# Mamba scans in rows of 1024 and 642 columns over two pairs of PSUM banks, with the kept states as a leading column

## The chip, the cores and the metric

The kernel runs as one launch on the 8 cores of one Trainium2 chip. Two cores share a batch element: both compute the whole of it up to the last attention block, where each takes half of the rows. Everything is fp32. The metric is the device time of the slowest core in microseconds (us); a time for the kernel is the median of its runs.

## The reference, cut to what matters

Four blocks follow one another on x (4, 512, 256) with a context (4, 64, 192): a cross-attention block, a transformer block, four Mamba layers, and a last transformer block. The change is in the Mamba layers alone:

```python
h = concat([p, x], axis=1)                     # 64 + 512 = 576 rows, 256 wide
for l in range(4):
    xi, z = split(rmsnorm(h) @ in_proj.T, 2)   # 512 channels each
    xi = silu(causal_conv4(xi))
    dt, Bm, Cm = split(xi @ x_proj.T, [16, 32])
    dt = softplus(dt @ dt_proj.T + b)
    dA  = exp(dt[..., None] * -exp(A_log))     # 512 channels x 16 states
    dBu = dt[..., None] * Bm[:, :, None, :] * xi[..., None]
    # over the 576 rows, per channel and state:
    #   s = dA * s + dBu ;   y += s * Cm
    h = h + ((y + xi * D) * silu(z)) @ out_proj.T
```

## The kernel before, in words

Feature-major layout: channels on the 128 partitions (512 channels are NE = 4 blocks, numbered e), rows of the sequence along the columns. The 576 rows are cut into a chunk of 256 and a chunk of 320 columns (CHUNKS). A layer and a chunk make an item g; items 0, 2, 4, 6 have 256 columns, items 1, 3, 5, 7 have 320 and continue the recurrence of the item before. An item has 16 states n, and an item and a state make a step.

One step runs over all engines:

- ScalarE (ACT) makes the decays, `decay` (L1943): exp(dt * rate), one activation per block e, into a PSUM bank of the ring DECAY. LOOK = 2 puts these two blocks ahead of the rest of ACT's program.
- GpSimd (POOL) makes the inputs, `state_input` (L2325): u times a row of B, all four blocks in one instruction, into one of DB = 3 buffers db, two steps ahead.
- VectorE (DVE) runs the recurrence, `scan` (L2237), into one of HH = 4 buffers hh. In an item of 256 columns two blocks are one scan (512 columns; the first decay of a row is forced to zero by the large value FORGET in dt, so that the second block starts anew). In an item of 320 columns each block is a scan of its own, which starts from the pointer operand kept[:, n, e].
- ACT copies the last column of the four blocks into kept (`keep`, L1980), in items of 256 columns.
- TensorE (PE) turns the states (`turn`, L1854 and L1856) into a bank of the ring TURNS, 128 rows of the sequence at a time (t = 0, 1; the last 64 rows of two states together, t = 2).
- The product with C and the sum over states: DVE does it in one instruction (`add`, L2255), or ACT scales (`scaled`, L1971) and POOL adds (`add` under gpsimd, L2344), as `by_pool` decides with POOL_STATES: all t = 0 are DVE's, and of t = 1 the states in POOL_STATES are POOL's, the others DVE's.

DECAY is banks 0, 1, 2 (one each), TURNS banks 3 and 4, SIDES banks 5, 6, 7. SIDES serves the side work: while item g is scanned, item g-1 is finished (back turn, gate, output product, h) and item g+1 is prepared (norm, input product, convolution, tanh, dt, softplus, gate). SideBanks gives a job the bank whose job began longest ago, and PE waits until that one was read.

The order is written by hand. Every engine walks the same 16 x 4 slots q = NE * n + e of an item; tables of slots (IN, IN_OUT, CONV, TANH, XI, Z, ZS and so on) say where a piece of side work stands. TURN_AT and ADD_AT put turns and sums at slots of the following steps. Item 0 is prepared alone, with the TURNS banks lent to SIDES; item 7 is finished alone, with the DECAY banks lent. SyncE (SP) issues the DMAs: the weights of the next layer wait for the last input product of item g+1 (Z[3]), and ACT's `tap` (L2077), in slots 1 to 20 of an odd item, waits for their landing.

## Time and profile before

| | us |
|---|---|
| median of 3 runs (1174.12, 1175.6, 1205.6) | 1175.6 |
| the profiled execution | 1154.6 |
| span of its slowest core, core 0 (all cores 1140.7 to 1152.5) | 1152.5 |
| Mamba items, first scan (435.8) to last scan (1009.3) | 573.5 |
| granted TensorE clock, mean of the span | 0.913 of full speed |

The profile is of one execution, on its slowest core. Its own time is 1.8% under the median of the three timed runs, so the sum of the prediction is made in its microseconds and the difference is then taken from the median. Engine names: PE is TensorE's matmuls, PEld its weight loads, DVE VectorE, ACT ScalarE, POOL GpSimd, SP SyncE. Busy time counts what overlaps once. Instructions of DVE and ACT that follow one another overlap a little, so that n of them take less than n times the duration of one.

### The profile page before, as it was taken

Reading aid. Unit: us, or ns where it says so; the run is one execution under the profiler, and the core shown is the slowest. Engines: PE = TensorE matmul, PEld = TensorE weight load, DVE = VectorE, ACT = ScalarE, POOL = GpSimd, SP = SyncE. Lnnn points to the kernel's source line nnn. Section 1 sums busy time; section 2 is a strip of 40 time slices with the busy share of each in tenths; the row PEclk is TensorE's granted clock in tenths of the full one; section 3 lists DMA queues with packets and bytes.
Section 4 is the critical chain, followed back from the end, with each engine's and each line's share of the span. In section 5 each row is a group of like instructions: output and inputs, shape, how many; then the busy total and the mean of one; then the engine's idle time right before and its main releaser. Section 6 shows DMA issues by size and latency. Waiting matters only on the chain. (4 is left out here: it accounts for less than half of the span.)

```text
span 1152.5 us, 13888 instructions; the slowest of 8 cores (1140.7 to 1152.5 us)
## 1 busy us (share of the span) xinstructions
PE 919.1 (80%) x4468; PEld 615.5 (53%) x4468; DVE 731.1 (63%) x1125; ACT 652.8 (57%) x1452; POOL 598.1 (52%) x400
## 2 busy tenths in 40 slices
PE   7889989988689476878888787887877874777867
PEld 4444445544444154566665665666656663555445
DVE  3411077851632018799877998779997799936641
ACT  1242344422311258978778887788887865624622
POOL 0200044420200009989978998889988898812410
PEclk9999999999899776989789898998989988888979
DMA  9402000000000301020110201102011011030000
GB/s 299 150 1 109 1 1 2 1 1 1 1 0 1 102 22 52 25 96 24 38 56 24 97 24 38 56 25 97 24 38 55 25 46 41 1 119 1 1 1 9
DMA packets 22103, 49.00 MB, mean 43 GB/s; under 512 B 2064, under 2 KB 18960, under 8 KB 20496
## 3 DMA queue, kind: packets, MB, share of 16 engines
q1 hardware_dynamic: 22032, 48.13, 12.7%
q8 instruction: 36, 0.59, 0.2%
q14 instruction: 35, 0.29, 0.1%
HBM read 47.71 MB, written 0.41 MB: 42 GB/s over the span
## 5 line engine op out<-in xcount | busy, mean ns | idle before, releaser
L2325 POOL TENSOR_TENSOR m_db<-m_u,m_bb 128x1024 f32<-128x1024 f32 (+1 forms) x128 | 335.8, 2631 | 6.7 <-DVE m_hh L2237 6.4
L1856 PE MATMUL psum<-cst,m_hh 128*128 128x128 f32 (+1 forms) x1152 | 183.0, 302 | 106.3 <-DVE m_hh L2237 68.3
L1943 ACT ACTIVATE psum<-m_dt,m_am 128x256 f32<-128x256 f32 (+1 forms) x512 | 244.4, 495 | 39.6 <-DVE m_hh L2237 36.7
L1856 PEld LDWEIGHTS psum<-cst,m_hh 128*128 128x128 f32 (+1 forms) x1152 | 140.9, 150 | 150.7 <-DVE m_hh L2237 85.3
L2237 DVE TENSOR_TENSOR_SCAN m_hh<-psum,m_kept,m_db 128x320 f32<-128x320 f32 x256 | 212.1, 866 | 13.4 <-ACT psum L1943 13.1
L2344 POOL TENSOR_TENSOR m_y_pool<-m_y_pool,m_ys 128x512 f32<-128x512 f32 x116 | 147.4, 1272 | 64.7 <-ACT m_ys L1971 64.2
L2237 DVE TENSOR_TENSOR_SCAN m_hh<-psum,m_db 128x512 f32<-128x512 f32 x128 | 151.9, 1210 | 26.1 <-ACT psum L1943 18.6
L837 POOL TENSOR_SCALAR a_pr<-a_pr,a_ri 128x512 f32<-128x512 f32 x64 | 43.7, 696 | 157.3 <-DVE a_ri L646 157.3
L2255 DVE SCALAR_TENSOR_TENSOR m_yt<-psum,m_bc,m_yt 128x512 f32<-128x512 f32 x144 | 105.4, 732 | 14.2 <-PE psum L1856 12.8
L1971 ACT ACTIVATE m_ys<-psum,m_bc 128x512 f32<-128x512 f32 x116 | 78.4, 675 | 26.6 <-PE psum L1854 21.8
L1712 PE MATMUL psum<-m_xn,k_shared 128*128 128x256 f32 (+1 forms) x256 | 84.1, 479 | 3.4 <-DVE m_xn L2195 3.1
L636 DVE TENSOR_REDUCE a_mx<-psum 128x2 f32<-128x1024 f32 x32 | 38.9, 1219 | 62.9 <-PE psum L586 62.9
L687 ACT ACTIVATE a_pr<-psum,a_mx 128x512 f32<-128x512 f32 x64 | 43.4, 684 | 54.0 <-DVE a_mx L636 54.0
L1712 PEld LDWEIGHTS psum<-m_xn,k_shared 128*128 128x128 f32 x256 | 56.5, 233 | 21.0 <-issue 7.1
L1738 PE MATMUL psum<-k_shared 128*128 128x256 f32 (+1 forms) x256 | 66.9, 406 | 0.0
L1738 PEld LDWEIGHTS psum<-k_shared 128*128 128x128 f32 x256 | 47.1, 189 | 12.4 <-issue 0.5
L428 DVE SCALAR_TENSOR_TENSOR h<-psum,a_v,h 128x512 f32<-128x512 f32 x8 | 6.0, 750 | 66.5 <-PE psum L325 60.4
L596 PEld LDWEIGHTS psum<-cst,a_pr 128*128 128x128 f32 x256 | 27.1, 141 | 32.0 <-DVE a_slots L669 16.1
L669 DVE COPY a_slots<-psum 128x512 f32<-128x512 f32 x64 | 40.5, 674 | 1.7 <-PE psum L596 1.7
L1171 ACT ACTIVATE a_slots<-psum 128x512 f32<-128x512 f32 x32 | 19.1, 597 | 39.4 <-PE psum L325 22.6
L596 PE MATMUL psum<-cst,a_pr 128*128 128x128 f32 x256 | 37.7, 280 | 4.6 <-POOL a_pr L837 3.8
L2408 POOL MEMSET m_consts<- 128x1 f32 x1 | 0.1, 99 | 78.9 <-POOLq L281 78.9
(302 smaller groups left out, 1599.9 us busy)
## 6 DMA issues: line engine op xcount, KB each, us to landing
m_bb<-b_rows SPq DMA_DIRECT2D x16, 640.0 KB, 3.9
m_bb<-b_rows SPq DMA_DIRECT2D x16, 512.0 KB, 3.7
k_shared<-w_in SPq DMA_DIRECT2D x4, 1376.0 KB, 6.4
a_w1a<-w1a_in SPq DMA_DIRECT2D x1, 4096.0 KB, 31.8
a_region<-w1b_in SPq DMA_DIRECT2D x1, 3072.0 KB, 12.0
a_slots<-w1b_in SPq DMA_DIRECT2D x1, 2048.0 KB, 14.6
...
```

The lines of the kernel that those rows point to most:

```text
L596: mm = nc.tensor.transpose(b[:, kt * P:(kt + 1) * P], self.pr[:, u % 6, kt * P:(kt + 1) * P], ident)
L687: nc.scalar.activation(self.pr[:, u % 6, :], self.full(f"{name} s {u}"), ACT.Exp, bias=self.nm[:, u % 8:u % 8 + 1], accum_out=self.smh[:, ...
L837: nc.gpsimd.tensor_scalar(self.pr[:, u % 6, :], self.pr[:, u % 6, :], self.rih[:, u % 8:u % 8 + 1], 1.0, ALU.mult, ALU.mult)\
L1712: mm = nc.tensor.matmul(full(job)[0:m, 0:w], lhs, rhs, start=k == 0, stop=k == n - 1)
L1738: mm = nc.tensor.matmul(full(f"{g} conv {e}")[:, 0:w], taps[:, layer_of(g) % 2, e, k, :], xc[:, g % NI, e, k:k + w], start=k == 0, stop=k ...
L1856: mm = nc.tensor.transpose(rows, state[:, tile(g, t)], ident)
L1943: nc.scalar.activation(decays(g, n, e), dt[:, g % 2, e, 0:w], ACT.Exp, scale=am[:, layer_of(g) % 2, e * DS + n:e * DS + n + 1])\
L1971: nc.scalar.activation(dst, full(f"{g} ht {n} {t}"), ACT.Identity, scale=bc[:, g % 2, t, at:at + 1], bias=0.0)\
L2237: nc.vector.tensor_tensor_scan(part(hh, (DS * g + n) % HH, w, es[0], es[-1] + 1), bank(DECAY[k % len(DECAY)])[:, 0:len(es) * w], part(db, ...
L2255: nc.vector.scalar_tensor_tensor(y, full(f"{g} ht {n} {t}")[0:r, :], c, y, ALU.mult, ALU.add)\
L2325: nc.gpsimd.tensor_tensor(part(db, (DS * g + n) % DB, w, 0, NE).rearrange("p (e w) -> p e w", e=NE), us[:, g % 2, :, 0:w], bb[:, at % 2, n ...
L2344: nc.gpsimd.tensor_tensor(y, y, ys[:, ring_of[g, n, t] % YS, :], ALU.add)\
```

## The change

- DECAY becomes two pairs of banks, (0, 1) and (2, 3). TURNS move to banks 4 and 5, SIDES shrink to banks 6 and 7.
- A scan of a 256-column item covers all four blocks: 1024 columns over a pair of banks, one instruction in place of two. It stands at slot e = 0 of its step.
- A 320-column item has rows of 321: a leading column with decay exp(FORGET * negative) = 0 and the kept state as its input. Two blocks are one scan of 642 columns, from 0.0, two instructions in place of four. The scan writes the kept state into the leading column and goes on from it. FORGET is written once into dt[:, 1, :, 0:1].
- ACT gets `seed`, one activation of 128x4 per step of an odd item, that copies kept into the leading columns of db. It stands ahead of the step's decay of block 0.
- A decay waits for the scan two back in the ring, which was three back before.
- POOL_STATES of the 256-column items lose states 5 and 10: DVE adds them for t = 1, and ACT's scaling and POOL's sum go.
- The tables of side work move by a slot in places; Z[3] goes from 58 to 59.

```diff
-            dt = sb("dt", [P, 2, NE, WC])
+            dt = sb("dt", [P, 2, NE, WC + 1])
...
-            db = sb("db", [P, DB, NE * WC])
+            db = sb("db", [P, DB, NE * (WC + 1)])
...
-            hh = sb("hh", [P, HH, NE * WC])
+            hh = sb("hh", [P, HH, NE * (WC + 1)])
...
-            DECAY, TURNS, SIDES = (0, 1, 2), (3, 4), (5, 6, 7)
+            DECAY, TURNS, SIDES = ((0, 1), (2, 3)), (4, 5), (6, 7)
...
-            POOL_STATES = ((1, 2, 3, 4, 5, 6, 7, 8, 9, 10, 11, 12, 13, 14),
+            POOL_STATES = ((1, 2, 3, 4, 6, 7, 8, 9, 11, 12, 13, 14),
...
-            CONV = (30, 33, 35, 38)
+            CONV = (31, 33, 36, 38)
...
-            Z = (53, 54, 57, 58)
+            Z = (53, 55, 58, 59)
...
-                     for es in (((0, 1), (2, 3)) if g % NI == 0 else ((0,), (1,), (2,), (3,)))]
+                     for es in (((0, 1, 2, 3),) if g % NI == 0 else ((0, 1), (2, 3)))]
...
+            def seeded(g):
+
+                return 1 if g % NI else 0
+
+            def row(g):
+
+                return width(g) + seeded(g)
+
+            def rows_in(buffer, depth, g, n):
+
+                return buffer[:, (DS * g + n) % depth, 0:NE * row(g)].rearrange("p (e w) -> p e w", e=NE)
+
+            def part(buffer, depth, g, n):
+
+                return rows_in(buffer, depth, g, n)[:, :, seeded(g):row(g)]
...
             def decays(g, n, e):
...
-                k, w = scan_of[g, n, e], width(g)
-                at = w * (e - scans[k][2][0])
-                return bank(DECAY[k % len(DECAY)])[:, at:at + w]
...
+                k = scan_of[g, n, e]
+                at = DECAY[k % len(DECAY)][0] * BANK + (e - scans[k][2][0]) * row(g)
+                return psum[:, at:at + row(g)]
...
-                        nc.scalar.activation(decays(g, n, e), dt[:, g % 2, e, 0:w], ACT.Exp,
+                        if seeded(g) and e == 0:
+                            seed(g, n)
+                        nc.scalar.activation(decays(g, n, e), dt[:, g % 2, e, 0:row(g)], ACT.Exp,
...
+                    def seed(g, n):
+
+                        i, m = divmod(DS * g + n - DB, DS)
+                        act.wait_ge(dve_done, pr.dve.at(f"{i} scan {m} {NE - 1}"))
+                        act.wait_ge(act_done, pr.act.at(f"{g - 1} keep {n}"))
+                        nc.scalar.activation(rows_in(db, DB, g, n)[:, :, 0:1], kept[:, n, :].unsqueeze(2), ACT.Copy)\
+                            .then_inc(act_done, pr.act.step())
...
-                        if e != es[SCAN_AT * (len(es) - 1)]:
+                        if e != es[0 if len(es) == NE else -1]:
                             return
...
-                        nc.vector.tensor_tensor_scan(part(hh, (DS * g + n) % HH, w, es[0], es[-1] + 1),
-                                                     bank(DECAY[k % len(DECAY)])[:, 0:len(es) * w],
-                                                     part(db, (DS * g + n) % DB, w, es[0], es[-1] + 1),
-                                                     kept[:, n, e:e + 1] if g % NI else 0.0, ALU.mult, ALU.add)\
+                        nc.vector.tensor_tensor_scan(scan_part(hh, HH, g, n, es), scan_decays(g, n, e), scan_part(db, DB, g, n, es),
+                                                     0.0, ALU.mult, ALU.add)\
...
-                        nc.gpsimd.tensor_tensor(part(db, (DS * g + n) % DB, w, 0, NE).rearrange("p (e w) -> p e w", e=NE), us[:, g % 2, :, 0:w],
+                        nc.gpsimd.tensor_tensor(part(db, DB, g, n), us[:, g % 2, :, 0:w],
...
+                    nc.gpsimd.memset(dt[:, 1, :, 0:1], FORGET).then_inc(pool_done, pr.pool.step("always anew"))
```

In the orders that follow, the scan is printed as SCALAR_TENSOR_TENSOR with the output m_hh, the sum has the output m_yt, and the line numbers of the changed kernel are its own (the scan is L2267 there, the sum L2283, the decay L1965, the seed L2010, the turns L1877).

VectorE in item 0, states 1 to 7, before:

```order
L2237 SCALAR_TENSOR_TENSOR m_hh<-psum,m_db 128x512 x2
L2255 SCALAR_TENSOR_TENSOR m_yt<-psum,m_bc,m_yt 128x512
L2237 SCALAR_TENSOR_TENSOR m_hh<-psum,m_db 128x512 x2
L2255 SCALAR_TENSOR_TENSOR m_yt<-psum,m_bc,m_yt 128x512
L2237 SCALAR_TENSOR_TENSOR m_hh<-psum,m_db 128x512
L2195 SCALAR_TENSOR_TENSOR m_xn<-h,m_va,psum 128x320 x2
L2237 SCALAR_TENSOR_TENSOR m_hh<-psum,m_db 128x512
L2255 SCALAR_TENSOR_TENSOR m_yt<-psum,m_bc,m_yt 128x512
L2237 SCALAR_TENSOR_TENSOR m_hh<-psum,m_db 128x512 x2
L2255 SCALAR_TENSOR_TENSOR m_yt<-psum,m_bc,m_yt 128x512
L2237 SCALAR_TENSOR_TENSOR m_hh<-psum,m_db 128x512 x2
L2255 SCALAR_TENSOR_TENSOR m_yt<-psum,m_bc,m_yt 128x512
```

The same place after:

```order
L2267 SCALAR_TENSOR_TENSOR m_hh<-psum,m_db 128x1024 x3
L2283 SCALAR_TENSOR_TENSOR m_yt<-psum,m_bc,m_yt 128x512
L2267 SCALAR_TENSOR_TENSOR m_hh<-psum,m_db 128x1024
L2283 SCALAR_TENSOR_TENSOR m_yt<-psum,m_bc,m_yt 128x512
L2267 SCALAR_TENSOR_TENSOR m_hh<-psum,m_db 128x1024
L2283 SCALAR_TENSOR_TENSOR m_yt<-psum,m_bc,m_yt 128x512
L2267 SCALAR_TENSOR_TENSOR m_hh<-psum,m_db 128x1024
L2283 SCALAR_TENSOR_TENSOR m_yt<-psum,m_bc,m_yt 128x512
L2225 SCALAR_TENSOR_TENSOR m_xn<-h,m_va,psum 128x320
L2267 SCALAR_TENSOR_TENSOR m_hh<-psum,m_db 128x1024
L2225 SCALAR_TENSOR_TENSOR m_xn<-h,m_va,psum 128x320
L2283 SCALAR_TENSOR_TENSOR m_yt<-psum,m_bc,m_yt 128x512 x2
```

Two scans of 512 columns became one of 1024, which stands ahead of the sum of the state before it instead of around it; the pair of sums in one row is state 5 with its second sum on VectorE.

ScalarE in item 1, around its states 2 to 4 (m_skips and k_shared are the taps of the next layer), before:

```order
L2077 ACTIVATE k_shared<-cst,m_va 128x128
L1943 ACTIVATE psum<-m_dt,m_am 128x320
L2077 ACTIVATE k_shared<-cst,m_va 128x128
L1943 ACTIVATE psum<-m_dt,m_am 128x320
L1971 ACTIVATE m_y_pool<-psum,m_bc 128x512
L2077 ACTIVATE m_skips<-cst,m_va 128x128
L1943 ACTIVATE psum<-m_dt,m_am 128x320
L1971 ACTIVATE m_y_pool<-psum,m_bc 128x512
L2077 ACTIVATE k_shared<-cst,m_va 128x128
L1943 ACTIVATE psum<-m_dt,m_am 128x320
L2077 ACTIVATE k_shared<-cst,m_va 128x128
L1943 ACTIVATE psum<-m_dt,m_am 128x320
```

The same place after:

```order
L1965 ACTIVATE psum<-m_dt,m_am 128x321
L2107 ACTIVATE k_shared<-cst,m_va 128x128
L2010 ACTIVATE m_db<-m_kept 128x4
L1965 ACTIVATE psum<-m_dt,m_am 128x321
L2107 ACTIVATE k_shared<-cst,m_va 128x128
L1965 ACTIVATE psum<-m_dt,m_am 128x321
L1993 ACTIVATE m_y_pool<-psum,m_bc 128x512
L2107 ACTIVATE m_skips<-cst,m_va 128x128
L1965 ACTIVATE psum<-m_dt,m_am 128x321
L1993 ACTIVATE m_y_pool<-psum,m_bc 128x512
L2107 ACTIVATE k_shared<-cst,m_va 128x128
L1965 ACTIVATE psum<-m_dt,m_am 128x321
```

The decays keep their places among the taps and gain one column each; the copy from m_kept into m_db is new, once a step.

TensorE in item 0, input products (L1712, after L1733) and convolution (L1738, after L1759) of item 1 between turns of the states, before:

```order
L1856 MATMUL psum<-cst,m_hh 128x128 x8
L1712 MATMUL psum<-m_xn,k_shared 128x320 x2
L1738 MATMUL psum<-k_shared 128x320 x4
L1856 MATMUL psum<-cst,m_hh 128x128 x8
L1738 MATMUL psum<-k_shared 128x320 x6
L1856 MATMUL psum<-cst,m_hh 128x128 x8
L1738 MATMUL psum<-k_shared 128x320 x6
L1856 MATMUL psum<-cst,m_hh 128x128 x8
```

The same place after:

```order
L1733 MATMUL psum<-m_xn,k_shared 128x320 x4
L1877 MATMUL psum<-cst,m_hh 128x128 x4
L1733 MATMUL psum<-m_xn,k_shared 128x320 x2
L1877 MATMUL psum<-cst,m_hh 128x128 x4
L1733 MATMUL psum<-m_xn,k_shared 128x320 x2
L1759 MATMUL psum<-k_shared 128x320 x2
L1877 MATMUL psum<-cst,m_hh 128x128 x4
L1759 MATMUL psum<-k_shared 128x320 x2
L1877 MATMUL psum<-cst,m_hh 128x128 x4
L1759 MATMUL psum<-k_shared 128x320 x4
L1877 MATMUL psum<-cst,m_hh 128x128 x4
L1759 MATMUL psum<-k_shared 128x320 x2
```

Some of the products stand a slot later, and with that between the two turns of a state (x4 each), where before they stood behind both (x8).

## Rows read from the trace of the kernel before

**Rows 1.** The page's first part: busy time, share of the span, instructions.
```profile
PE 919.1 (80%) x4468; PEld 615.5 (53%) x4468; DVE 731.1 (63%) x1125; ACT 652.8 (57%) x1452; POOL 598.1 (52%) x400
```

**Rows 2.** Windows by item: items 0, 4, 5, 6 and 7.
```profile
core 0: us, PE busy (x) PEld busy (x) DVE busy (x) ACT busy (x) POOL busy (x), PEclk, DMA share, GB/s
435.80:494.37 58.57, 44.73 (x209) 32.54 (x209) 51.05 (x60) 52.28 (x122) 55.81 (x31) 0.85 0.15 44
...
715.76:784.69 68.93, 58.15 (x285) 42.65 (x285) 54.89 (x69) 54.10 (x124) 58.84 (x34) 0.90 0.16 50
784.69:859.90 75.21, 60.99 (x346) 49.23 (x346) 69.16 (x103) 62.85 (x136) 66.41 (x35) 0.89 0.13 46
859.90:928.29 68.39, 54.88 (x285) 40.40 (x285) 54.73 (x69) 54.22 (x126) 58.49 (x34) 0.94 0.14 44
928.29:1009.30 81.01, 53.54 (x301) 42.76 (x301) 76.94 (x103) 48.28 (x98) 69.24 (x34) 0.82 0.07 23
```

**Rows 3.** Windows of item 5 (320 columns), two steps each.
```profile
784.69:792.20 7.51, 4.75 (x23) 4.34 (x24) 7.51 (x12) 5.29 (x14) 7.51 (x5) 0.68 0.32 134
792.20:801.70 9.50, 9.31 (x62) 8.26 (x61) 9.01 (x16) 8.41 (x22) 7.67 (x3) 0.89 0.21 69
801.70:812.00 10.30, 7.36 (x47) 5.88 (x45) 9.46 (x15) 9.48 (x22) 7.50 (x4) 1.00 0.01 2
812.00:821.75 9.75, 7.80 (x46) 6.44 (x46) 8.79 (x13) 8.95 (x18) 9.03 (x6) 1.00 0.19 68
821.75:829.90 8.15, 8.15 (x51) 7.02 (x50) 8.15 (x14) 5.89 (x13) 7.80 (x5) 1.00 0.00 0
829.90:839.80 9.90, 7.61 (x46) 4.96 (x44) 8.99 (x15) 7.93 (x18) 8.47 (x5) 1.00 0.02 4
839.80:851.00 11.20, 8.96 (x38) 6.79 (x39) 8.36 (x14) 9.93 (x18) 9.59 (x7) 0.60 0.14 47
851.00:859.90 8.90, 7.05 (x41) 5.55 (x40) 8.90 (x16) 6.97 (x16) 8.84 (x6) 0.93 0.17 59
```

**Rows 4.** Who waited for whom over the eight items: total us, times, longest.
```profile
ACT psum L1943 <- DVE m_hh L2237: 36.7, 61, 9.8
DVE m_hh L2237 <- ACT psum L1943: 31.7, 18, 3.4
```

**Rows 5.** Groups by line and shape, 435 to 1010 us: busy, mean ns, idle before.
```profile
L2237 DVE TENSOR_TENSOR_SCAN m_hh<-psum,m_kept,m_db 128x320 f32<-128x320 f32 x256 | 212.1, 866 | 13.4 <-ACT psum L1943 13.1
L2325 POOL TENSOR_TENSOR m_db<-m_u,m_bb 128x1280 f32<-128x1280 f32 x64 | 185.3, 2902 | 3.3 <-DVE m_hh L2237 3.0
...
L2237 DVE TENSOR_TENSOR_SCAN m_hh<-psum,m_db 128x512 f32<-128x512 f32 x128 | 151.9, 1210 | 26.1 <-ACT psum L1943 18.6 <-POOL m_db L2325 7.4
L2325 POOL TENSOR_TENSOR m_db<-m_u,m_bb 128x1024 f32<-128x1024 f32 x64 | 150.6, 2359 | 3.5 <-DVE m_hh L2237 3.5
L2344 POOL TENSOR_TENSOR m_y_pool<-m_y_pool,m_ys 128x512 f32<-128x512 f32 x115 | 146.1, 1272 | 60.9 <-ACT m_ys L1971 60.4
...
L2255 DVE SCALAR_TENSOR_TENSOR m_yt<-psum,m_bc,m_yt 128x512 f32<-128x512 f32 x142 | 103.9, 731 | 12.9 <-PE psum L1856 11.6
L1971 ACT ACTIVATE m_ys<-psum,m_bc 128x512 f32<-128x512 f32 x115 | 77.7, 675 | 22.3 <-PE psum L1854 17.4 <-PE psum L1856 4.8
...
L1738 PE MATMUL psum<-k_shared 128*128 128x320 f32 x128 | 36.5, 432 | 0.0
...
L1980 ACT ACTIVATE m_kept<-m_hh 128x4 f32<-128x4 f32 x64 | 12.5, 195 | 0.0
```

**Rows 6.** Timeline of DVE, scans in a row: start, us, engine, line.
```profile
672.12 3.20 DVE L2237 TENSOR_TENSOR_SCAN m_hh<-psum,m_kept,m_db 128x320 f32<-128x320 f32 x4
...
779.46 2.33 DVE L2237 TENSOR_TENSOR_SCAN m_hh<-psum,m_db 128x512 f32<-128x512 f32 x2
```

**Rows 7.** Timeline of ACT: the first tap of item 5, and keep.
```profile
787.98 0.40 ACT L2077 ACTIVATE m_skips<-cst,m_va 128x128 f32<-128x128 f32 x1 [1.90 <-DMA m_va<-v_in]
...
788.74 0.19 ACT L1980 ACTIVATE m_kept<-m_hh 128x4 f32<-128x4 f32 x1
788.84 0.38 ACT L2077 ACTIVATE k_shared<-cst,m_va 128x128 f32<-128x128 f32 x1
```

More of the change, by code:

```diff
@@ L1851, in turn @@
                             for e in range(NE):
-                                rows, state = s[half * r:(half + 1) * r, e * P:(e + 1) * P], part(hh, (DS * g + m) % HH, width(g), e)
+                                rows, state = s[half * r:(half + 1) * r, e * P:(e + 1) * P], part(hh, HH, g, m)[:, e, :]
                                 if half:
@@ L1931, in decay @@
                         g, n, e = units[u]
-                        w = width(g)
                         if n == 0:
@@ L1979, in keep @@
                         act.wait_ge(dve_done, pr.dve.at(f"{g} scan {n} {NE - 1}"))
[L1980 to L1981 removed]
+                        nc.scalar.activation(kept[:, n, :].unsqueeze(2), rows_in(hh, HH, g, n)[:, :, row(g) - 1:row(g)], ACT.Copy)\
                             .then_inc(act_done, pr.act.step(f"{g} keep {n}"))
+                    def seed(g, n):
[4 more added lines that the diff above has]
+                            .then_inc(act_done, pr.act.step())
                     def side(q, post, pre):
```

51 lines of the change are left out of this document (26 added, 25 removed).

## The prediction

> **What bounds the kernel now.** The page's first part comes first: over the whole span no engine is full, TensorE is at 80% and VectorE at 63% [rows 1]. That mean mixes stages, so the second view is the windows by item. The reader is to see two kinds of item. In an item of 320 columns VectorE is busy 69.2 of 75.2 us (92%), GpSimd 66.4 (88%), ScalarE 62.9 (84%), TensorE 61.0. In an item of 256 columns nobody is above 86%: of 68.9 us GpSimd has 58.8, TensorE 58.2, VectorE 54.9, ScalarE 54.1. Item 7, with the closing work on it, is VectorE's: 76.9 of 81.0 [rows 2].
>
> The third view is item 5 by two steps. The bound moves within the item: VectorE and GpSimd are both full at the start and the end, ScalarE is level with VectorE in the third and fourth window (9.48 against 9.46, 8.95 against 8.79), TensorE shows full in the fifth, ScalarE has 9.9 of 11.2 in the seventh, where softplus and two table loads stand [rows 3]. The fourth view is the waits between the two engines that share the ring of decays: ScalarE waited 36.7 us for a bank that a scan still read (9.8 of it once), VectorE 31.7 us for decays, in 18 long waits [rows 4]. So VectorE is first among near equals, and what it gives up is quickly met by the next engine.
>
> **The scans.** The trace has no scan of 1024 or 642 columns. It has 128x320 at 866 ns and 128x512 at 1210 ns [rows 5]. The line through both gives 344 / 192 = 1.79 ns per column, hence 2.13 us for 1024 and 1.44 us for 642. But the short form reads its start from kept and may carry more fixed cost than the long one, so the slope is a lower end. The upper end charges all of the long form to its columns: 1210 / 512 = 2.36 ns, hence 2.42 and 1.52 us. I take the middle, 2.08 ns: 1210 + 512 x 2.08 = 2.27 us, and 1210 + 130 x 2.08 = 1.48 us.
>
> The Trainium skill ("DVE: opcode table, instruction layouts, handler registers and perf-mode slots", Datapath and trigger behaviour) says that the built-in scan runs at half throughput, and "VectorE: DVE Perf Modes" (Specifications) gives a clock of 0.96 GHz: an estimate of 2.08 ns per column. By that rule the sum is the one below; by the slope of the two forms alone, 1.79 ns, each odd item would give another 1.2 us of VectorE and each even item 2.2.
>
> What follows one another overlaps. Four scans of 320 took 3.20 us in a row, 0.09 less per joint than four times 866; two of 512 took 2.33 [rows 6]. Per step of an odd item VectorE now has 3.20, then 2 x 1.48 - 0.08 = 2.88: 0.32 less, 5.1 us per item (4.0 to 6.2 by the ends). Per step of an even item 2.33 against 2.27: 0.06 less, 1.0 us per item (from 1.4 more to 3.2 less).
>
> **The two sums.** States 5 and 10 of each even item: VectorE gets 2 x 0.73 = 1.5 us, ScalarE loses 2 x 0.675 = 1.35, GpSimd 2 x 1.27 = 2.5 [rows 5]. VectorE's even item comes out 0.5 us up.
>
> **The seed.** 16 activations of 128x4 per odd item. The nearest row is keep, the same shape: 195 ns each [rows 5], but the next activation starts 0.10 us after it [rows 7]. So 1.6 to 3.1 us more of ScalarE per odd item; I take 1.6, since the shape and the overlap are those of the row. It stands in ScalarE's order ahead of the decay of block 0; its wait on the scan three steps back is weaker than the decay's own on the step before. One more column per decay is 64 columns per item, under 0.1 us.
>
> **What of this reaches the end: odd items 1, 3, 5.** VectorE's relief per window of two steps is 0.64 us, ScalarE's burden 0.2, and a window can't fall under its next engine [rows 3]. First window: GpSimd is full, nothing. Second: 9.50 with TensorE at 9.31, nothing. Third: ScalarE 9.5 + 0.2 of 10.3, 0.3. Fourth: ScalarE and GpSimd at 9.0, 0.3. Fifth: VectorE full, GpSimd 7.8, TensorE shown full, 0.2. Sixth: VectorE 9.0, ScalarE 7.9, GpSimd 8.5 of 9.9, nearly the whole, 0.6. Seventh: ScalarE's, 0.1. Eighth: GpSimd 8.84 of 8.90, 0.1. Sum 1.6 us, three times 4.8. The ends are the whole 6.2 each, and 1 us of loss each if ScalarE takes the seeds at full length where it leads.
>
> **Item 7.** ScalarE has only 48.3 of 81.0 [rows 2], so little stands behind VectorE except GpSimd's 69.2. I take 4.0 of the 5.1 (1 to 6.2).
>
> **Even items 0, 2, 4, 6.** Two things pull against each other. The two sums take 2.5 us from the busiest engine and 1.35 from ScalarE, but at two states only. The scan of 1024 columns starts once all four decays are there, where the first of two scans started after two; during softplus nothing of the step can be scanned. And the sum of the state before now stands behind the whole scan, so the turn, which needs the bank that this sum reads, starts up to 0.73 us after the scan's end, where it started at the end. GpSimd works two steps ahead, which covers both as long as a step takes 3.6 us (2.36 + 1.27 [rows 5]). If the cover is gone it is 0.7 us a step where VectorE and TensorE lead. I take 0.5 us of gain per item, 2.0 in all (gain 2.5 each, which is all that GpSimd loses, to a loss of 1.5 each).
>
> **TensorE's order and the two side banks.** In some states input products or half a convolution now stand between the two turns. That is two matmuls of 432 ns [rows 5], 0.9 us for the second turn, in three or four states of an item, on an engine that in those windows is itself full; side jobs wait for one of two banks where they had three, and item 0's preparation has four where it had five. Behind a waiting side product all of TensorE's turns queue, behind these ScalarE's scaling, and behind that GpSimd's sums. The tables leave one slot between the reader and the next writer. I take 0.3 us per item, 2.0 with the preparation (none to 8, 1 us an item). The weights' DMA waits for Z[3], a slot later; ScalarE's first tap already waits 1.9 us for it in item 5 [rows 7]. TensorE's order around Z[3] is the same, so I count it at nothing; a whole slot (69 us / 64 = 1.1 us) in three items would be 3.
>
> GpSimd's product writes rows of 320 at a stride of 321. Its cost per element hardly moves between rows of 256 and 320 (2359 / 1024 = 2.30 and 2902 / 1280 = 2.27 ns [rows 5]), so nothing; 3% would be 1.4 us an odd item, on the busiest engine of its ends.
>
> **The sum.** -4.8 - 4.0 - 2.0 + 2.0 = -8.8, so -9 us: the profiled execution's 1154.6 would become 1145.8. Against the median, 1.8% higher, the same difference gives 1175.6 - 9 = 1167. About 2%, 23.5 us, is what a measurement of this kernel tells from no change.
>
> **Rivals.**
> *VectorE sets the pace throughout.* For it: 92% and 95% in the odd items, and the 36.7 us that ScalarE waited for banks. Then all of its relief comes out, 4 x 5.1, more with the slope of 1.79 (4 x 6.2), and GpSimd's 2.5 in three or four even items: 25 to 35 us, taken as 28: 1148. Against it: the windows in which ScalarE or GpSimd are level with it. Chance 0.18.
>
> *ScalarE or GpSimd takes its place at once.* The seeds stand on ScalarE where it is level, GpSimd's work in odd items isn't touched. Odd items give nothing, item 7 gives 2, even items nothing: 1174. Against it: the sixth window and item 7. Chance 0.22.
>
> *Slower: the side banks and the later turns.* TensorE waits in order for a side bank, and the turn after it is late. For it: TensorE has up to 100% of windows in which input products and convolution stand. It decides from the point where the turn's delay exceeds what GpSimd is ahead, about one step of 3.6 us; then it costs a product's place plus a bank wait, 1 to 2 us at each of the three groups of side jobs (input, convolution, gate), some 4 us in each of seven items, 28, less the 8 gained elsewhere: 1196. Chance 0.08.
>
> *The long scans don't save.* At 2.36 ns per column odd items gain 4.0 of VectorE in place of 5.1, so 8.8 becomes 6.9 there, and even items lose 1.4 of VectorE with the scans beside the 1.5 of the sums: their gain of 2.0 is gone, and 2.0 more. -6.9 + 2.0 + 2.0 = -3: 1173. Chance 0.07.
>
> **How the numbers follow.** The forecast has 0.45, its own range 1160 to 1173. The cases at 1174 and 1173 lie within 2%, the one at 1148 is over it, the one at 1196 two thirds of the time over 2% slower and otherwise within. That gives faster 0.18, slower 0.06, same 0.76. The range that leaves out 2 in 10 reaches to 1148 on one side and past 1175.6 by half of the slower case on the other: 1147 to 1183.
>
> **What would show it.** Right: a scan of 642 columns at 1.48 us and of 1024 at 2.27; seeds at 0.19 us; odd items 1, 3, 5 at 73 to 74 us with ScalarE and GpSimd near 90% and VectorE at 85%; item 7 at 77; even items within a microsecond of 68.9; ScalarE's wait for a decay bank well under 36.7 us. Wrong: odd items under 71 us (VectorE was the pace), waits of TensorE's side products (input products and convolution) for a bank that grow by more than a few us, even items above 70, or a GpSimd product above 2.95 us.

## The result, and the profile after

The changed kernel took 1249.7 us, median of 4 runs (1234.4 to 1304.9), against 1174.9 us of the kernel before in the same comparison (1167.5 to 1205.6): ratio 1.0665, 95% interval [1.0549, 1.0781]. In some executions one half of the chip runs at a lower granted clock and the time is some per cent longer; such runs are in the medians of this document and not in its ratios. The changed kernel is slower by 6.7%, where 1167 had been forecast and the range ended at 1183. Its profiled execution took 1234.4 us, with a span of 1232.2 us on core 3, the core of the page.

The page's first part, to be read against [rows 1]:

```profile
PE 960.9 (78%) x4468; PEld 635.9 (52%) x4468; DVE 709.2 (58%) x941; ACT 652.6 (53%) x1508; POOL 586.6 (48%) x393
```

VectorE did what the change meant it to do: 21.9 us less work in 184 fewer instructions. TensorE has the same 4468 matmuls. So the time did not come from work. The windows by item show where it stands, items 0 to 7 (columns as in [rows 2]):

```profile
core 3: us, PE busy (x) PEld busy (x) DVE busy (x) ACT busy (x) POOL busy (x), PEclk, DMA share, GB/s
456.60:534.19 77.59, 51.47 (x214) 35.89 (x215) 51.41 (x45) 52.97 (x123) 56.35 (x30) 0.76 0.12 40
534.19:610.05 75.86, 62.76 (x344) 50.41 (x343) 64.86 (x70) 63.66 (x151) 64.77 (x35) 0.84 0.12 43
610.05:696.82 86.77, 63.92 (x290) 45.61 (x290) 55.34 (x54) 53.96 (x125) 58.20 (x32) 0.82 0.13 42
696.82:771.10 74.28, 58.52 (x344) 47.38 (x343) 64.80 (x70) 63.44 (x151) 63.61 (x35) 0.91 0.12 43
771.10:857.37 86.27, 61.76 (x290) 43.78 (x290) 55.35 (x54) 53.96 (x125) 58.74 (x32) 0.86 0.13 43
857.37:931.56 74.19, 58.42 (x344) 47.28 (x343) 64.50 (x70) 63.44 (x151) 63.71 (x35) 0.91 0.12 43
931.56:1017.80 86.24, 61.71 (x290) 43.67 (x290) 55.35 (x54) 53.95 (x125) 58.79 (x32) 0.86 0.10 34
1017.80:1090.06 72.26, 51.45 (x297) 41.17 (x295) 66.17 (x71) 47.33 (x111) 66.15 (x34) 0.86 0.07 26
```

The even items, which have the scans of 1024 columns, went from 58.6, 70.3, 68.9 and 68.4 us to 77.6, 86.8, 86.3 and 86.2: 70.7 us in all, with VectorE, ScalarE and GpSimd about as busy as before and TensorE 4 to 7 us busier. VectorE has 55.35 us of work in item 4, as against 54.89, in a window 17 us longer. The odd items 1, 3 and 5 went from 75.9, 75.2 and 75.2 to 75.9, 74.3 and 74.2. Item 7 went from 81.0 to 72.3, of which some 5 us belong to core 0 alone: on core 1 of the kernel before it took 76.09. On core 1 the eight items together went from 565.8 to 633.4 us and the span from 1143.6 to 1211.3, so the whole of the loss lies in the items.

```profile
922.92:999.01 76.09, 54.45 (x300) 43.53 (x300) 71.27 (x103) 48.31 (x98) 69.34 (x35) 0.80 0.08 25
```

(That row is core 1 of the kernel before, item 7.) The waits of after over the eight items say who stood still: line waited for, total us, times, longest.

```profile
DVE m_hh L2267 <- ACT psum L1965: 118.9, 54, 4.3
POOL m_y_pool L2372 <- ACT m_ys L1993: 114.7, 60, 6.3
PEld psum L1877 <- DVE m_yt L2283: 54.4, 43, 3.3
ACT k_shared L2047 <- PE psum L1733: 23.3, 12, 4.5
```

The first row answers to the second of [rows 4]: VectorE's scans waited 31.7 us in 18 long waits for decays, now 118.9 in 54. The groups by line and shape tell which scans those are (busy, mean ns of one, idle before):

```profile
L2267 DVE TENSOR_TENSOR_SCAN m_hh<-psum,m_db 128x642 f32<-128x642 f32 x128 | 188.5, 1482 | 14.0 <-ACT psum L1965 12.7 <-issue 0.5
L2353 POOL TENSOR_TENSOR m_db<-m_u,m_bb 128x1280 f32<-128x1280 f32 x64 | 185.4, 2900 | 13.0 <-DVE m_hh L2267 12.7
...
L2267 DVE TENSOR_TENSOR_SCAN m_hh<-psum,m_db 128x1024 f32<-128x1024 f32 x64 | 146.4, 2288 | 113.7 <-ACT psum L1965 106.2 <-POOL m_db L2353 7.2
...
L2010 ACT ACTIVATE m_db<-m_kept 128x4 f32<-128x4 f32 x64 | 12.8, 200 | 11.9 <-DVE m_hh L2267 11.8
```

Of the 118.9 us, 106.2 stand before the 64 long scans. They last what the sum had given them (2288 ns for 2.27 us; the scans of 642 columns 1482 for 1.48), but they start late. A piece of the timeline shows the place: item 6, states 5 to 7, VectorE, ScalarE and the input products of TensorE (start, us, engine, line; in brackets the idle time before and what ended it).

```profile
959.28 0.68 ACT L1993 ACTIVATE m_ys<-psum,m_bc 128x512 f32<-128x512 f32 x1
959.97 1.28 ACT L2039 ACT_TABLE_LOAD   x1
961.27 1.27 ACT L1965 ACTIVATE psum<-m_dt,m_am 128x256 f32<-128x256 f32 x3
962.18 2.29 DVE L2267 TENSOR_TENSOR_SCAN m_hh<-psum,m_db 128x1024 f32<-128x1024 f32 x1 [2.55 <-ACT psum L1965]
...
964.38 0.52 DVE L2225 SCALAR_TENSOR_TENSOR m_xn<-h,m_va,psum 128x320 f32<-128x320 f32 x1
...
964.96 4.12 PE L1733 MATMUL psum<-m_xn,k_shared 128*128 128x320 f32 x8 [4.30 <-DVE m_xn L2225]
...
967.50 0.44 ACT L2047 ACTIVATE k_shared<-psum 128x320 f32<-128x320 f32 x1 [4.46 <-PE psum L1733]
967.83 0.47 ACT L1965 ACTIVATE psum<-m_dt,m_am 128x256 f32<-128x256 f32 x1
...
969.45 0.87 ACT L1965 ACTIVATE psum<-m_dt,m_am 128x256 f32<-128x256 f32 x2
...
969.96 2.29 DVE L2267 TENSOR_TENSOR_SCAN m_hh<-psum,m_db 128x1024 f32<-128x1024 f32 x1 [3.73 <-ACT psum L1965]
```

The reader is to follow one circle. The scan at 962.18 waited 2.55 us for decays that stand in ScalarE's order behind a scaling and a table load. Behind that scan in VectorE's order stands the norm's output m_xn. It comes at 964.38, and TensorE had stood 4.30 us for it. Behind TensorE's product stands ScalarE's copy L2047, which had stood 4.46 us, and behind that copy stand the decays of the next scan, which so begins 3.73 us late.

The same happens behind the other side jobs of item 6. TensorE's side products waited once for each of three outputs of VectorE, 3.8 to 4.3 us at a time:

```profile
PE psum L1733 <- DVE m_xn L2225: 4.3, 1, 4.3
PE psum L1733 <- DVE m_bc L2248: 4.1, 1, 4.1
PE psum L1733 <- DVE m_xi L2231: 3.8, 1, 3.8
```

In item 6 of the kernel before, the wait for m_xi is 0.9 us, and none is listed for the other two. So the loss isn't spread over the steps. Counted from one scan of block 0 to the next, states 0, 4, 6, 11, 12 and 14 of item 6 lost 3.1 to 4.3 us each (state 6 went from 3.9 to 7.8), states 5, 8 and 9 lost 1.3 to 1.8, and the other seven gave 8.7 us back, 3.4 of them at state 13. The circle is closed where a side job passes from VectorE over TensorE to ScalarE, and behind it the step is short again.

TensorE's clock fell in this place too. Two windows around the eight input products, columns as above:

```profile
960.66:964.96 4.30, 0.00 (x1) 0.00 (x1) 2.78 (x3) 2.36 (x6) 3.35 (x3) 0.61 0.27 91
964.96:969.10 4.14, 4.14 (x10) 2.73 (x11) 1.27 (x2) 0.81 (x2) 1.94 (x1) 0.58 0.02 4
```

TensorE stood idle for 4.30 us, and the products behind the idle time took 4.14 us at a mean granted clock of 0.58, most of it at the lower level of 1.2 GHz. In the whole of item 6 the granted clock fell from 0.94 to 0.86, and TensorE's busy time rose from 54.9 to 61.7 us for the same kind of work.

Why the scan comes so early: each state has four slots, numbered 0 to 3. ScalarE makes the decay of a block two slots ahead (LOOK = 2), so blocks 0 and 1 of a state are made in slots 2 and 3 of the state before, blocks 2 and 3 in slots 0 and 1 of their own. The scan of 1024 columns stands at slot 0, ahead of all that VectorE does in this state, and needs all four. Before, a scan of blocks 0 and 1 stood at slot 1 and one of blocks 2 and 3 at slot 3, each with its decays made two slots earlier.

### The profile page after: what moved, and what is told of

The parts are those of the page before. It is cut to its first block and busy times, and to the rows that moved or that the text cites. A ratio compares the mean times of both kernels' runs of the same rounds, so it can differ in the third digit from the quotient of the medians.

```text
span 1232.2 us, 13569 instructions; the slowest of 8 cores (1206.8 to 1232.2 us)
## 1 busy us (share of the span) xinstructions
PE 960.9 (78%) x4468; PEld 635.9 (52%) x4468; DVE 709.2 (58%) x941; ACT 652.6 (53%) x1508; POOL 586.6 (48%) x393
## 5 line engine op out<-in xcount | busy, mean ns | idle before, releaser
L2267 DVE TENSOR_TENSOR_SCAN m_hh<-psum,m_db 128x642 f32<-128x642 f32 (+1 forms) x192 | 335.0, 1751 | 127.7 <-ACT psum L1965 118.9
L1877 PE MATMUL psum<-cst,m_hh 128*128 128x128 f32 (+1 forms) x1152 | 186.8, 304 | 102.7 <-DVE m_hh L2267 44.1
L1965 ACT ACTIVATE psum<-m_dt,m_am 128x256 f32<-128x256 f32 (+1 forms) x512 | 243.5, 495 | 16.6 <-DVE m_hh L2267 15.0
L1877 PEld LDWEIGHTS psum<-cst,m_hh 128*128 128x128 f32 (+1 forms) x1152 | 146.4, 153 | 148.4 <-DVE m_yt L2283 55.1
L2372 POOL TENSOR_TENSOR m_y_pool<-m_y_pool,m_ys 128x512 f32<-128x512 f32 x108 | 136.7, 1269 | 119.9 <-ACT m_ys L1993 119.6
L1733 PE MATMUL psum<-m_xn,k_shared 128*128 128x256 f32 (+1 forms) x256 | 97.5, 530 | 36.2 <-DVE m_xn L2225 19.7
L2283 DVE SCALAR_TENSOR_TENSOR m_yt<-psum,m_bc,m_yt 128x512 f32<-128x512 f32 x152 | 110.5, 734 | 20.2 <-PE psum L1877 20.1
L1993 ACT ACTIVATE m_ys<-psum,m_bc 128x512 f32<-128x512 f32 x108 | 72.9, 675 | 36.0 <-PE psum L1875 22.6
L1733 PEld LDWEIGHTS psum<-m_xn,k_shared 128*128 128x128 f32 x256 | 61.0, 255 | 57.6 <-DVE m_xn L2225 21.6
L1759 PE MATMUL psum<-k_shared 128*128 128x256 f32 (+1 forms) x256 | 69.7, 408 | 6.4 <-DVE m_xi L2231 6.4
L1759 PEld LDWEIGHTS psum<-k_shared 128*128 128x128 f32 x256 | 45.8, 189 | 18.9 <-DVE m_xi L2231 8.5
L596 PEld LDWEIGHTS psum<-cst,a_pr 128*128 128x128 f32 x256 | 31.8, 155 | 30.6 <-DVE a_slots L669 15.5
L586 PE MATMUL psum<-a_slots 64*128 64x512 f32 x128 | 43.2, 760 | 2.5 <-ACT a_pr L687 1.8
L1875 PE MATMUL psum<-cst,m_hh 128*64 128x128 f32 x256 | 41.0, 312 | 0.0
```

Source lines behind the costliest of these rows:

```text
L596: mm = nc.tensor.transpose(b[:, kt * P:(kt + 1) * P], self.pr[:, u % 6, kt * P:(kt + 1) * P], ident)
L1733: mm = nc.tensor.matmul(full(job)[0:m, 0:w], lhs, rhs, start=k == 0, stop=k == n - 1)
L1759: mm = nc.tensor.matmul(full(f"{g} conv {e}")[:, 0:w], taps[:, layer_of(g) % 2, e, k, :], xc[:, g % NI, e, k:k + w], start=k == 0, stop=k ...
L1877: mm = nc.tensor.transpose(rows, state[:, tile(g, t)], ident)
L1965: nc.scalar.activation(decays(g, n, e), dt[:, g % 2, e, 0:row(g)], ACT.Exp, scale=am[:, layer_of(g) % 2, e * DS + n:e * DS + n + 1])\
L1993: nc.scalar.activation(dst, full(f"{g} ht {n} {t}"), ACT.Identity, scale=bc[:, g % 2, t, at:at + 1], bias=0.0)\
```

## The experiments

Theory 1 was that circle: a long wait at the head of VectorE's order. The rivals were the two side banks with their new tables (the slower case of the prediction), the sheer length of one long scan, and, for the odd items, ScalarE's seeds or the load of GpSimd. Items are given as their eight lengths in us on core 0, if nothing else is said; the medians of the kernel before beside them are 1175.5 us (19 runs) for e1 to e8, 1172.1 (8) for e9 to e12, 1181.0 (14) for e13 and e14. Times of one or two runs scatter by more than the items do, so the items decide wherever a ratio is missing. The items scatter as well: within the one profiled execution of the kernel before, item 5 is 75.0 us on one core and 76.7 on another. A difference of less than about 2 us on one core is therefore read only where the median over the eight cores shows it too.

### e1: all else of the change, but two scans of 512 columns

```diff
-                     for es in (((0, 1, 2, 3),) if g % NI == 0 else ((0, 1), (2, 3)))]
+                     for es in ((0, 1), (2, 3))]
```

> The changed kernel, with the 256-column items back at two scans of 512 columns a step (blocks 0-1 and 2-3, at slots 1 and 3); side banks, tables, seeds and POOL_STATES stay as changed. Theory 1 (the one long scan holds VectorE's whole queue until all four decays are there, and this closes a loop through TensorE and ScalarE): items 2, 4, 6 go from 86 back to 68 to 72 us, the time to 1165 to 1185 us, ratio about 1.00. Theory 2 (two side banks stall TensorE): the even items stay at 83 to 86 us, ratio about 1.06.

Median 1172.9 us (10 runs), ratio 0.9912 [0.9852, 0.9972]. Items 61.9, 74.5, 68.8, 74.5, 68.7, 74.6, 68.3, 73.6. The windows of items 5 and 6, and the wait that had grown:

```profile
780.04:854.68 74.64, 59.24 (x348) 48.11 (x347) 64.69 (x71) 63.40 (x151) 66.56 (x36) 0.91 0.13 45
854.68:922.93 68.25, 55.67 (x287) 39.65 (x287) 56.07 (x70) 54.23 (x126) 56.12 (x31) 0.95 0.14 43
```

```profile
DVE m_hh L2267 <- ACT psum L1965: 34.2, 25, 3.5
```

That one line gives the loss back: by the medians over the eight cores the items together take 569.5 us, as against 568.4 before and 633.3 in the changed kernel. So the long scan at slot 0 is what cost them. What is left of the change is about even with the kernel before, not faster in its items: item 0 takes 2.7 us more (61.3 for 58.6), item 7 takes 4.0 less (72.5 for 76.5). The same place of item 6 in the timeline of e1 (core 3):

```profile
907.96 1.22 DVE L2267 TENSOR_TENSOR_SCAN m_hh<-psum,m_db 128x512 f32<-128x512 f32 x1
908.51 1.28 ACT L2039 ACT_TABLE_LOAD   x1
909.04 2.32 PE L1733 MATMUL psum<-m_xn,k_shared 128*128 128x320 f32 x8
...
909.80 1.27 ACT L1965 ACTIVATE psum<-m_dt,m_am 128x256 f32<-128x256 f32 x3
910.71 1.22 DVE L2267 TENSOR_TENSOR_SCAN m_hh<-psum,m_db 128x512 f32<-128x512 f32 x1 [0.88 <-ACT psum L1965]
```

The table load is the same, but a scan that already had its decays runs beside it, and m_xn was made before it: TensorE did not stand waiting for it, and the eight input products take 2.32 us, not 4.12, at a granted clock of 1.00:

```profile
909.04:911.40 2.36, 2.32 (x10) 1.33 (x8) 1.48 (x3) 2.35 (x6) 2.36 (x2) 1.00 0.62 210
```

### e2: the long scan at slot 3, where its last decay has been made

```diff
-                        if e != es[0 if len(es) == NE else -1]:
+                        if e != es[-1]:
```

> The changed kernel with the scan of 1024 columns at slot 3 of its step instead of slot 0, so that what VectorE has in slots 0 to 2 stands ahead of it. Theory 1: the place in the queue is the cost, so items 2, 4, 6 fall from 86 to under 78 us and the ratio to 1.00 to 1.03. Theory 2: the even items stay within 2 us of 86, ratio about 1.06.

Median 1208.5 us (4 runs from 1179.5 to 1247.8, without a ratio). Items 69.1, 75.4, 73.0, 75.8, 73.5, 75.6, 73.8, 72.3; item 6:

```profile
873.25:947.10 73.85, 58.49 (x278) 41.99 (x279) 54.93 (x53) 52.24 (x121) 58.58 (x33) 0.87 0.12 40
```

Some 8 to 14 us of each even item's loss are gone. 4 to 6 above e1 stay in items 2, 4 and 6, and 7 in item 0.

### e3: the kernel before, with two side banks and the new tables

```diff
-            DECAY, TURNS, SIDES = (0, 1, 2), (3, 4), (5, 6, 7)
+            DECAY, TURNS, SIDES = (0, 1, 2), (3, 4), (5, 6)
...
-            CONV = (30, 33, 35, 38)
+            CONV = (31, 33, 36, 38)
```

(and the other eight tables of the change.)

> The kernel before (three decay banks, short scans) with the changed tables of side work and with two side banks (5 and 6) instead of three. Theory 1: the even items stay within 2 us of 69 and the ratio is 0.99 to 1.01. Theory 2: the even items go to 80 us or more and the ratio to 1.04 or more.

Median 1178.1 us (12 runs), ratio 1.0192 [1.0094, 1.0290]. Items 60.5, 76.3, 69.3, 76.3, 68.2, 76.3, 69.3, 78.8: 575.0 in all, 1.6 more than on core 0 of the kernel before, whose item 7 was out of line. By the medians over the eight cores it is 574.6 against 568.4, 6 us more, 2.4 of them in item 0 and 2.3 in item 7.

```profile
881.94:951.22 69.28, 55.38 (x287) 40.36 (x287) 55.13 (x68) 54.27 (x126) 59.27 (x34) 0.95 0.15 43
```

No even item comes near 80 us, so the banks are not the cause of the loss. The ratio is larger than these 6 us (0.5%). In the profiled execution the rest stands on cores 0 and 1 alone and ahead of the items: core 0 reached its first scan at 455.0 us with a granted clock of 0.88 until then, core 3 at 435.7 with 0.95, as core 0 of the kernel before did at 435.8 with 0.95. Both ran the same 1434 matmuls there.

### e4, e7, e8, e12: decays made further ahead

e4 sets LOOK to 4 everywhere. e7 makes decays four ahead in the even items only, with the long scan at slot 0; e8 is e7 with the scan at slot 3. e12 is e1 with decays three ahead in even items.

```diff
-            LOOK = 2
+            LOOK = 4
```

```diff
+                    def ahead(slot):
+                        while made[0] < len(units) and made[0] - (2 if units[made[0]][0] % NI else 4) <= slot:
+                            decay(made[0])
+                            made[0] += 1
```

> The changed kernel with LOOK = 4, so that ScalarE makes the decays four blocks ahead of its other work instead of two. Theory 1: the scan no longer waits for decays that stand behind side work; VectorE's waits for decays in items 2, 4, 6 fall from 22.7 us to under 10 and the items to under 76 us, ratio 0.99 to 1.02. Theory 2: the even items stay within 3 us of 86.

> The changed kernel with decays four blocks ahead in even items alone (two in odd items). Place theory: items 2, 4, 6 at 72 to 75 us as with LOOK = 4, the odd items back from 85 to 88 to 74 us, ratio 1.00 to 1.02.

> As the run with decays four ahead in even items alone, and the long scan at slot 3. Each of the two took even items from 86 to 72 to 75 us. If both remove the same wait, together they give no more than either, 71 to 74 us; if a wait of each is left, 68 to 70 us.

> The run with two scans, with decays three blocks ahead in even items instead of two. VectorE still waits for decays in even items there; if ScalarE's lead is what is short, items 2, 4, 6 fall from 68.7 to 66 to 68 us, ratio to before 0.98 to 0.99; if GpSimd and TensorE carry them, no change.

e4: 1219.8 us (4 runs), ratio 1.0304 [1.0142, 1.0466], items 62.9, 88.1, 72.3, 88.5, 72.3, 85.1, 74.6, 77.8. Items 1 and 2 of it:

```profile
498.79:586.91 88.12, 64.05 (x345) 49.60 (x344) 65.16 (x71) 64.36 (x151) 66.43 (x36) 0.88 0.13 44
586.91:659.26 72.35, 59.47 (x291) 43.01 (x290) 55.22 (x55) 53.65 (x125) 55.93 (x31) 0.88 0.16 44
```

The even items did as theory 1 says: with the same long scan at the same slot they fell from some 86 us to 72, 72 and 75. The odd items rose by 11 to 14 us, which no theory had. In an odd item the decays' banks hold one state, so a decay asked for four ahead waits for a scan of its own state, and all of ScalarE's other work waits behind it. The traces bear this out: in item 1 of e4 ScalarE's seeds and decays waited 17.6 us for scans, in item 1 of e7, with two ahead there, 2.2 us, and the odd items of e7 are at 77.0, 78.4 and 76.1. e7: 1184.9 us (2 runs), items 64.0, 77.0, 71.2, 78.4, 73.7, 76.1, 74.0, 70.9. e8: 1194.1 us (one run), items 68.3, 75.5, 72.5, 75.7, 72.4, 77.5, 72.1, 71.8.

The two remedies don't add up: they remove the same wait, e7 more than half of it and e8 the whole (the table below). What stays is 2 to 6 us over e1 in items 2, 4 and 6. e12: 1195.0 us (6 runs), even items 63.4, 71.3, 70.1, 72.0, 1 to 4 us above e1, where 66 to 68 had been expected. With two scans to a step the decays' banks hold one state in even items too. The greater lead took VectorE's waits for decays in item 6 from 4.5 to 3.7 us and raised ScalarE's waits for scans from 9.3 to 13.7, so it moved the wait instead of removing it.

### e5, e6, e9: place, banks and length apart

e5 is the changed kernel with both short scans at slot 0 of even items, the first waiting for its own two decays only. e6 does the same with the kernel before, so with three side banks and the old tables. e9 is e5 with the first short scan waiting for all four decays, as the long one does.

```diff
+                            if e == 0 and g % NI == 0:
+                                scan(g, n, 0, (0, 1))
+                                scan(g, n, 0, (2, 3))
```

```diff
-                        dve.wait_ge(act_done, pr.act.at(f"{g} da {n} {es[-1]}"))
+                        dve.wait_ge(act_done, pr.act.at(f"{g} da {n} {es[-1] if g % NI else NE - 1}"))
```

> The changed kernel with two scans of 512 columns in even items, both at slot 0 of the step: the place of the long scan without its length. Place theory (VectorE's queue is held at slot 0 for decays that ScalarE makes in slot 1, and ScalarE's side work waits for what is queued behind): items 2, 4, 6 at 83 to 88 us as with the long scan, ratio 1.05 or more. Length theory (one instruction that starts only with all four decays): they stay near the 69 us of the two scans at slots 1 and 3, ratio about 1.00.

> The kernel before (three side banks, old tables, three decay banks) with both 512-column scans of an even item at slot 0. If the place costs by itself: items 2, 4, 6 at 80 us or more. If it takes the place and two side banks together: under 76 us, and well under the run with two side banks of the same call.

> As the run with two 512-column scans at slot 0 of even items, where the first scan now waits for all four decays, as the long scan does. If the long scan's own part of the cost is this wait, items 2, 4, 6 go from 77 to 84 to 87 us, as in the changed kernel (86.2). If it is something in the long instruction itself, they stay at 77 to 79 us.

Medians 1202.1, 1190.9 and 1257.9 us (one run each). Even items of e5 69.2, 77.1, 77.5, 77.2; of e6 69.4, 78.8, 78.7, 78.7; of e9 81.3, 91.7, 92.3, 89.6. Odd items 1, 3 and 5 are at 74.8 to 76.7 in all three. Item 6 of each, in that order:

```profile
907.92:985.11 77.19, 59.62 (x290) 42.49 (x290) 56.85 (x70) 54.28 (x126) 58.03 (x32) 0.85 0.13 38
```

```profile
887.71:966.44 78.73, 62.52 (x287) 45.18 (x288) 55.41 (x69) 54.75 (x126) 60.29 (x34) 0.83 0.12 38
```

```profile
941.71:1031.30 89.59, 63.01 (x284) 44.91 (x283) 56.07 (x69) 54.01 (x125) 57.42 (x32) 0.83 0.10 33
```

The table sets item 6 of the kernels beside what VectorE waited in it (core 3 for the changed kernel, core 0 for the others; us):

| kernel | scans of a step in even items | item 6 | scans waited for decays | sums waited for turns |
|---|---|---|---|---|
| before | two, slots 1 and 3 | 68.4 | 4.1 | 2.5 |
| e1 | two, slots 1 and 3 | 68.3 | 4.5 | 1.4 |
| e5 | two, slot 0 | 77.2 | 17.3 | 0.7 |
| e6 | two, slot 0, three side banks | 78.7 | 19.5 | 1.8 |
| changed | one, slot 0 | 86.2 | 27.4 | 2.5 |
| e9 | two, slot 0, both wait for all four decays | 89.6 | 31.3 | 2.1 |
| e7 | one, slot 0, decays four ahead | 74.0 | 10.9 | 4.5 |
| e2 | one, slot 3 | 73.9 | 3.1 | 8.7 |
| e8 | one, slot 3, decays four ahead | 72.2 | 0 | 9.7 |

With the scans at slot 0 an item grows with the wait for decays, by 0.7 to 0.9 us for each us of it above e1's. The wait of the second half alone costs some 9 us (e5), the wait of both 18 in the changed kernel and 21 to 24 in e9. So a loss of this size needs no long instruction. How much of e9's last step is the wait itself isn't shown: two short scans leave room for one state in the decays' banks where long ones leave room for two, and ScalarE's decays waited 14.4 us for scans in item 6 of e9, 0.2 in the changed kernel. e6 pays the same 9 to 10 us with three side banks, so the banks play no part in that half.

Two of the expectations were missed. e5 was to reach 83 to 88 us by the place of the scan or to stay at 69 by its length, and stands between, since its first half had its decays in time; e9 was put at 84 to 87 and came out above. e6 at 78.7 lies between its two cases as well, 80 or more and under 76.

### e10, e11, e13, e14: what the odd items and the small edits hang on

All four start from e1. e10 makes a second activation of 128x4 behind each seed, into a tile that nobody reads. e11 takes the two sums back to GpSimd. e13 gives three more sums of each odd item to VectorE. e14 has the old tables.

```diff
-                           (1, 2, 4, 5, 7, 8, 10, 11, 13, 14))
+                           (1, 3, 5, 7, 9, 11, 13))
```

> The run with two scans (512 columns, slots 1 and 3 of even items) with a second activation of 128x4 behind each seed, into a tile that nobody reads: 16 more in each odd item. At the 0.10 us taken in the prediction: items 3 and 5 1 to 2 us longer where ScalarE leads, ScalarE busy 1.6 us more per item. At 0.195 us or with a drain behind each: 3 us or more. If ScalarE is not what bounds odd items: under 0.5 us.

> The run with two scans, with states 5 and 10 of even items given back to ScalarE and GpSimd (POOL_STATES of before). The prediction priced moving them at 0.5 us of gain per even item: then items 2, 4, 6 are 0.5 us longer than with the two sums on VectorE, ratio to before 0.99 to 1.00. If they matter fully, 2 us longer each.

> The run with two scans, with three sums fewer on GpSimd in each odd item (states 1, 3, 5, 7, 9, 11, 13 instead of ten; VectorE adds the others, ScalarE scales three fewer): GpSimd 3.8 us and ScalarE 2.0 us less, VectorE 2.2 us more per odd item. If GpSimd and ScalarE took VectorE's place as the pace of odd items: items 3 and 5 at 71 to 73 us instead of 74.5, ratio to before 0.98 to 0.99. If the chain through all engines sets it, whoever is busy: within 0.7 us of 74.5.

> The run with two scans, with the tables of side work (input products, convolution, tanh, gate) of the kernel before. If the moved tables cost what the prediction took for TensorE's order: items 2, 4, 6 0.3 to 1 us shorter than 68.7 and 69.2. If they were needed for the two side banks: 1 us or more longer.

e10: 1156.2 us (one run), items 61.3, 76.7, 70.9, 75.1, 68.8, 74.7, 68.9, 72.4. Item 5 of it, for comparison with the first row of e1:

```profile
789.23:863.94 74.71, 58.88 (x348) 47.73 (x347) 64.77 (x71) 64.62 (x166) 66.24 (x36) 0.91 0.13 45
```

15 more activations show and 1.2 us more of ScalarE; the item is 0.1 us longer, and item 3 is 0.6. Items 1 and 2 are some 2 us longer, but item 2 has no seeds at all. The medians over the eight cores of one execution each:

| kernel | item 0 | 1 | 2 | 3 | 4 | 5 | 6 | 7 |
|---|---|---|---|---|---|---|---|---|
| before | 58.6 | 75.3 | 68.4 | 75.3 | 68.6 | 75.2 | 68.4 | 76.5 |
| changed | 77.5 | 75.9 | 86.7 | 74.3 | 86.3 | 74.2 | 86.2 | 72.3 |
| e1 | 61.3 | 76.2 | 69.2 | 76.2 | 69.3 | 75.3 | 69.2 | 72.5 |
| e3 | 61.0 | 75.3 | 69.4 | 74.6 | 71.0 | 75.2 | 69.3 | 78.8 |
| e10 | 61.2 | 76.5 | 69.2 | 76.2 | 69.3 | 75.2 | 69.3 | 72.7 |
| e11 | 61.1 | 75.8 | 69.1 | 75.8 | 69.1 | 75.7 | 68.8 | 72.4 |
| e13 | 61.4 | 75.3 | 69.4 | 74.5 | 69.0 | 75.0 | 69.0 | 78.1 |
| e14 | 61.1 | 76.2 | 68.6 | 76.1 | 68.5 | 75.8 | 68.6 | 72.4 |

In them e10 differs from e1 by at most 0.3 us: the second activation costs nothing. e11: 1175.5 us (5 runs), items 60.8, 75.7, 69.4, 75.3, 68.1, 75.9, 68.8, 72.2: in the even items 0.1 to 0.4 us less than e1 by the medians, so the two sums are worth nothing there. e13: 1174.3 us (11 runs), ratio 1.0027 [0.9987, 1.0067]; its item 5 (core 3):

```profile
780.03:854.78 74.75, 60.20 (x352) 47.86 (x351) 66.71 (x73) 62.32 (x149) 64.62 (x34) 0.91 0.13 45
```

Against the first row of e1 VectorE has 2.0 us more there, ScalarE 1.1 and GpSimd 1.9 less, and the item is the same, 74.75 for 74.64 us. By the medians items 1, 3 and 5 are 0.9, 1.7 and 0.3 us shorter than e1's, where a pace set by GpSimd and ScalarE was to give 1.5 to 3.5 in items 3 and 5, and item 7 is 5.6 longer. So in items 1, 3 and 5 no load of one engine shows clearly as their pace; what chain sets them was not traced step by step. e14: 1168.2 us (one run), items 60.6, 76.5, 68.8, 76.7, 69.2, 76.1, 68.5, 72.4: core 0 has longer odd items than e1's, but the medians over the eight cores are the same there within 0.5 us, and items 2, 4 and 6 are 0.6 to 0.8 shorter. So the new tables seem to cost 0.6 to 0.8 us in an even item, by one execution of each.

No version is faster than the kernel before by 2%. e1's ratio is 0.9% under it, with an interval that ends at 0.9972; its items don't show this gain.

## Why the prediction was wrong

**The step that failed** is the one on the even items: "GpSimd works two steps ahead, which covers both", with a gain of 0.5 us an item and a loss of 1.5 as its worst end. Measured was a loss of 16.5 to 19.0 an item, 70.7 in all. The prediction had seen the fact itself, that the scan starts only once all four decays are there. It priced that by the lead of GpSimd, the engine that feeds the scan with products. But what stood behind the waiting scan was VectorE's own queue, m_xn above all, and behind it TensorE, ScalarE and again the decays. A lead on GpSimd is no cover for that circle. The prediction had a price for the cover gone, 0.7 us a step, which is 11 us an item, and left it out of its range. e1 took the wait away and with it the loss; e5 gave half of it back, e9 the whole; e4 and e7 kept scan and slot and took away some 12 to 16 us by the lead of the decays alone.

**The slower rival** had the sign and not the mechanism. It named waits of TensorE for one of two side banks, 28 us. e3 has the two banks and some 6 us in its items, e6 has three banks and half of the loss. TensorE's input products did wait, but for m_xn. Its point of decision, a turn late by more than a step, was not what decided either.

**The sizes of the scans** were right: 2288 ns for 2.27 us, 1482 for 1.48. From 512 (1210 ns, [rows 5]) to 1024 columns it is 1078 / 512 = 2.11 ns a column. By the Trainium skill's rule ("DVE: opcode table, instruction layouts, handler registers and perf-mode slots", Datapath and trigger behaviour: half throughput; with the clock of "VectorE: DVE Perf Modes", Specifications) an estimate gives 2.08, and the trace agrees. VectorE's odd item fell from 69.2 to 64.5, 4.7 us for 5.1.

**The odd items 1, 3 and 5** gave 0.1 to 1.0 us each on the cores compared, 2.0 in all, and 1.4 by the medians over the eight cores, where 4.8 stood in the sum. The term was oversized, and its reason was doubtful: window by window it let the next busiest engine set the floor, and e10 added load to ScalarE without moving the item. In e1 the odd items gained nothing by the medians.

**Item 7** gave 3.8 us against core 1 of before (76.1 to 72.3), where 4.0 stood in the sum. By the medians over the eight cores it is 4.2. Against core 0 it would be 8.7, but there the kernel before had a long wait, below.

**The seed** takes 200 ns (195 in the nearest row), and in e10 doubling it cost 0.1 and 0.6 us in items 5 and 3: none of what it asks of ScalarE shows in the time. **GpSimd's product** at a stride of 321 takes 2900 ns as against 2902: nothing, as forecast. **The two sums** are worth nothing (e11), where 0.5 us an item had been taken for the even items. **Side banks and TensorE's order** cost some 6 us in the items of e3, where 2.0 had been taken, inside the stated end of 8. Of the 6, 2.4 stand in item 0, which e1 has longer by 2.7 too.

With e1 in the place of the change, the forecast of 1167 / 1175.6 = 0.993 would have been met (0.991), but by luck: by the medians its items are 1.1 us longer than before, where the sum had 8.8 less. The other terms were off by up to 4 us each. The one wait at the head of a queue was off by 70.

**What stays open.** Three kernels hold the long scan with little or none of that wait (e2, e7, e8), and their items 2, 4 and 6 stay at 71 to 74 us, 2 to 6 above e1's. In e7 VectorE still waited 10.9 us for decays in item 6, 6 more than in e1. In e2 and e8, with the long scan at slot 3, it waited hardly or not at all for decays, but its sums waited 8.7 and 9.7 us for turns, where e1 has 1.4: the turns of a state come behind the whole long scan. TensorE's clock was lower as well (0.86 in item 6 of e7, 0.95 in e1); no run tells these apart. Nor was the clock's share of the 70.7 us measured by itself. The long scan with three side banks could not be tried, since the double banks of the decays leave two of the eight for them. The chain that sets the odd items and what makes item 0 longer with two side banks are open as well.
